# The vector masks of the second tensor pass move from VectorE to GpSimd

## The edit

`mask15` gets two slots. In ten2 the operation that fills it leaves VectorE's `pick` and is made by GpSimd, which waits until the pick of two groups earlier has used the slot; VectorE waits for it ahead of the pick of the vectors, as before. GpSimd makes the masks of groups 0 and 1 ahead of its loop, and the mask of group n + 1 ahead of its work on the halves of group n.

```diff
--- before.py
+++ after.py
@@ -111,7 +111,7 @@
         pieces = sb("pieces", [EP, 2, G, PARTS * MSG2], bf16)
         chosen = sb("chosen", [EP, 2, G, F + NV])
         tsum = sb("tsum", [EP, 2, G, NV])
-        mask15 = sb("mask15", [EP, G, 3 * WIN])
+        mask15 = sb("mask15", [EP, 2, G, 3 * WIN])
         ring_ea9 = sb("ring_ea9", [EP, 2, G, ND8 + 1])
 
         xs = sb("xs", [P, HI, F])
@@ -566,6 +566,14 @@
                     first_rest(i, s)
                     last_piece(i, s)
 
+                def mask(i, s):
+                    n = 2 * i + s
+                    pool.wait_ge(q.found_taken, earlier[name] + n)
+                    T.tensor_tensor(mask15[:, s, :, :].rearrange("p g (c h) -> p g c h", h=WIN),
+                                    meta[:, group_of(n), M_R:M_R + 3].unsqueeze(3).broadcast_to([EP, G, 3, WIN]),
+                                    hot5[:, group_of(n), :, 0].unsqueeze(2).broadcast_to([EP, G, 3, WIN]),
+                                    ALU.mult).then_inc(q.mask_made, 1)
+
                 if name in ("ten1", "ten2"):
                     def halve_and_split(i, s, before):
                         halve(i, s, 0)
@@ -573,11 +581,18 @@
                         halve(i, s, 1)
                         last_piece(*before)
 
+                    if name == "ten2":
+                        mask(0, 0)
+                        mask(0, 1)
                     halve(0, 0, 0)
                     halve(0, 0, 1)
                     with pool.Fori(0, SSTEPS - 1) as i:
+                        if name == "ten2":
+                            mask(i + 1, 0)
                         halve_and_split(i, 1, (i, 0))
                         lo_copy(name, i + 1, 0)
+                        if name == "ten2":
+                            mask(i + 1, 1)
                         halve_and_split(i + 1, 0, (i, 1))
                         lo_copy(name, i + 1, 1)
                     halve_and_split(SSTEPS - 1, 1, (SSTEPS - 1, 0))
@@ -1509,11 +1524,6 @@
 
                 def pick(i, s):
                     n = 2 * i + s
-                    hot = hot5[:, group_of(n), :, 0]
-                    if name == "ten2":
-                        V.tensor_tensor(mask15[:, :, :].rearrange("p g (c h) -> p g c h", h=WIN),
-                                        bc(meta[:, group_of(n), M_R:M_R + 3].unsqueeze(3), [EP, G, 3, WIN]),
-                                        bc(hot.unsqueeze(2), [EP, G, 3, WIN]), ALU.mult).then_inc(q.mask_made, 1)
                     dve.wait_ge(q.found, earlier[name] + n + 3)
                     for b in range(2):
                         last = V.tensor_tensor(
@@ -1524,7 +1534,7 @@
                         dve.wait_ge(q.mask_made, n + 1)
                         last = V.tensor_tensor(
                             picked_v, bank(7)[:, 0:G * WIN * 3 * NV].rearrange("p (g j c) -> p g j c", g=G, j=NV),
-                            bc(mask15[:, :, :].unsqueeze(2), [EP, G, NV, 3 * WIN]), ALU.mult)
+                            bc(mask15[:, s, :, :].unsqueeze(2), [EP, G, NV, 3 * WIN]), ALU.mult)
                     last.then_inc(q.found_taken, 1)
 
                 def add_picked(i, s):
```

## What the kernel has to compute

```python
rhat = edge_vec / (jnp.linalg.norm(edge_vec, axis=-1, keepdims=True) + 1e-12)
sh1 = rhat * float(np.sqrt(3.0))
...
w = _edge_weights(edge_attr, fc1_w1, fc1_b1, fc1_w2, fc1_b2)
wa = w[:, :NS * NS].reshape(E, NS, NS)
wb = w[:, NS * NS:].reshape(E, NV, NS)
s = s0[dst]
v = v0[dst]
path_a = jnp.einsum('ei,eij->ej', s, wa)
path_b = jnp.einsum('eic,ec,eij->ej', v, sh1, wb) * float(1.0 / np.sqrt(3.0))
msg = (path_a + path_b) * float(1.0 / np.sqrt(NS + NV))
node1 = _seg_mean(msg, src, N)
```

## Baseline

| | |
|---|---|
| median of 3 runs | 7058.59 us (7057.12 to 7059.9) |
| the profiled execution | 7059.06 us, span 7057.2 us |
| VectorE busy | 5551.5 us (79%) |
| TensorE busy | 4829.9 us (68%) |
| ScalarE busy | 3590.1 us (51%) |
| GpSimd busy | 2796.3 us (40%) |
| VectorE, 5560 to 5820 us (inside ten2) | 252.89 of 260.00 us |
| TensorE, same stretch | 216.00 us, granted clock 0.81 |
| GpSimd, same stretch | 118.42 us |

### One profiled run, no edit

The page is one execution under the profiler, slowest core; times in us unless marked ns, Lnnn a source line. Parts: engine busy times, 40 slices in busy tenths (PEclk is TensorE's granted clock), DMA queues, the critical chain, the costliest instruction groups (busy, mean ns, idle before and its releaser), DMA issues. The chain is left out here.

```text
span 7057.2 us, 175667 instructions
## 1 busy us (share of the span) xinstructions
PE 4829.9 (68%) x49031; PEld 3133.1 (44%) x49241; DVE 5551.5 (79%) x9554; ACT 3590.1 (51%) x9211; POOL 2796.3 (40%) x3968
## 2 busy tenths in 40 slices
PE   4544544677756666566666667888878888886776
PEld 0222222444433344355545554555545555554555
DVE  9666666444479989777767778999989999997888
ACT  0333333333321111188868885555545555555887
POOL 0777777100024445322212224656644444441221
PEclk9677676888878889899989997777778888887999
DMA  5111111666755422222212211222211111112332
GB/s 213 48 48 48 48 48 48 192 206 207 210 151 143 143 85 84 59 58 57 56 42 56 56 56 56 63 65 62 62 52 56 56 56 56 55 56 41 64 63 55
DMA packets 534954, 578.41 MB, mean 82 GB/s; under 512 B 191882, under 2 KB 293898, under 8 KB 534922
## 3 DMA queue, kind: packets, MB, share of 16 engines
q1 hardware_dynamic: 473898, 465.19, 24.0%
q10 hardware_dynamic: 35936, 87.07, 3.6%
q0 software_dynamic: 25088, 25.74, 1.0%
HBM read 395.64 MB, written 182.15 MB: 82 GB/s over the span
## 5 line engine op out<-in xcount | busy, mean ns | idle before, releaser
L635 ACT ACTIVATE od<-iota,lo_ring 128x128 bf16<-128x128 f32 x5280 | 1613.7, 388 | 78.2 <-PE ps L994 59.7
L973 PE MATMUL ps<-parts,turned 128*128 x19008 | 1298.6, 230 | 120.7 <-issue 118.4
L973 PEld LDWEIGHTS ps<-parts,turned 128*128 128x128 bf16 x19008 | 1118.3, 111 | 569.4 <-issue 495.1
L557 POOL TENSOR_TENSOR rest<-message,pieces 128x128 f32<-128x128 f32 (+1 forms) x924 | 576.2, 624 | 1936.7 <-ACT pieces L710 1936.7
L1015 PE MATMUL ps<-wfc,hidden 49*128 49x320 f32 x4224 | 970.4, 579 | 278.7 <-DVE prod L1547 275.1
L552 POOL TENSOR_TENSOR prod<-prod 128x640 f32<-128x640 f32 x528 | 771.6, 1461 | 942.9 <-DVE prod L1547 942.9
L1500 DVE TENSOR_TENSOR spr<-pieces,region 128x1920 bf16<-128x1920 bf16 x660 | 764.2, 1158 | 358.4 <-POOL pieces L562 356.1
L520 POOL DMA_INDIRECT sorted_cells<-mixed,row_at x784 | 823.7, 1051 | 397.7 <-issue 246.9
L1004 PE MATMUL ps<-spr,od 128*128 128x240 bf16 x4224 | 557.0, 278 | 489.0 <-DVE spr L1500 425.1
L710 ACT CAST pieces<-message 128x128 bf16<-128x128 f32 (+1 forms) x924 | 279.4, 302 | 1194.4 <-DVE message L1473 463.6
L1547 DVE TENSOR_TENSOR prod<-ps,chosen 128x640 f32<-128x640 f32 x1056 | 816.5, 813 | 59.5 <-DVE tsum L1561 29.1
(11 more groups left out here) (244 smaller groups left out, 7016.6 us busy)
## 6 DMA issues: line engine op xcount, KB each, us to landing
turned<-turned_src SPq DMA_DIRECT2D x528, 256.0 KB, 2.6
lo_wide<-lo_rows SPq DMA_DIRECT2D x264, 256.0 KB, 3.9
turned<-turned_dst SPq DMA_DIRECT2D x264, 256.0 KB, 2.7
hidden_all<-prod ACTq DMA_DIRECT2D x132, 384.0 KB, 3.3
hidden<-hidden_all SPq DMA_DIRECT2D x528, 96.0 KB, 2.3
sorted_cells<-mixed ACTq DMA_DIRECT2D x2, 16896.0 KB, 78.3
mixed<-sorted_cells SPq DMA_DIRECT2D x132, 256.0 KB, 4.4
turned_dst<-turned SPq DMA_DIRECT2D x132, 256.0 KB, 4.4
```

Source lines behind the costliest of these rows:

```text
L557: T.tensor_tensor(rest[:, s, :, 0:width], message[:, s, :, 0:width], pieces[:, s, :, 0:width], ALU.subtract).then_inc(q.rest_ready, 1)
L635: last = A.activation(to[:, j, :], iota[:, 0:EP], ACT.Abs, bias=lo(j), scale=-1.0)
L973: last = M.matmul(o, lhs, view[:, part, bass.ds(of[j] * width, width)], start=part == 0, stop=part == PARTS - 1)
```

## Measured

The kernel now needs 1.5% less time.

The changed kernel takes 6949.02 us (median of 4 runs, 6945.94 to 6953.19) against 7058.21 us of the kernel before (median of 4 runs): a ratio of 0.9845, 95% interval 0.9828 to 0.9863, or 109 us less. The profiled execution has a span of 6946.9 us, 110.3 us under the 7057.2 us of before.

What follows compares the result with a forecast made beforehand. VectorE was taken to bound the second tensor pass. Removing the mask's hold of 0.81 to 0.89 us in 132 groups saves 107 to 117 us: 7058.6 less 112 gives 6947 us, between 6932 and 6985.

Steps and rivals of the forecast that it cites:

- the 970 ns of VectorE's mask were a wait for GpSimd's running operation: Second tensor pass: the mask's 970 ns were read as two SBUF inputs waiting for GpSimd's halving, not as work.
- VectorE is the bound, and the mask holds it 0.81 to 0.89 us a group: Second tensor pass: VectorE bounds; between message's end and the first pick the mask holds its queue 0.81 to 0.89 us.
- The saving in all: 107 to 117 us, 112 in the middle: Second tensor pass: the hold over 132 groups gives 107 to 117 us, with nothing taking its place on VectorE.
- GpSimd's mask costs about 475 ns and is free: On GpSimd: a mask about its subtraction's size, 475 ns, fits in idle time of 4.5 us a group.
- No new collision: GpSimd makes the mask while VectorE multiplies out of PSUM, so the collision should not come back; no size given.
- TensorE is next, with 0.3 us to spare: TensorE's own order of some 7.04 us a group fits against VectorE's new 7.30 to 7.38 us.
- a risk of 5% on all groups: Lower clock or queues' register work stretches TensorE's order to 7.4 us; saving shrinks to 0.8 us a group, 105 us.
- The strongest way to the other side: GpSimd's mask waits for ScalarE's one-hot, delays halvings and third pieces; 0.9 us a group lost, 7065 us; slower: 0.03.

## Looking back

### Why the prediction was right

The main cause: the 970 ns of VectorE's mask were a wait for GpSimd's running operation. Both inputs of the mask lie in SBUF, and it started 0.57 us into GpSimd's halving of 1.39 us. With the mask on VectorE at a moment when GpSimd idles it took 0.27 us, and the kernel 6975.1 us instead of 7060.6. With the halving cut from 1395 to 1094 ns and nothing else touched the mask fell from 970 to 670 ns, and the kernel took 7018.9 us. With one SBUF input in place of two, beside the same running halving, it took 0.27 us, and the kernel 6976.2 us. That last edit made it a TENSOR_REDUCE as well, but the pick behind it, a TENSOR_TENSOR with one input in PSUM, ran beside the same halving in 0.88 us, its usual length.

The Trainium skill, page "SBUF — State Buffer", section "Who interferes with whom", states that a VectorE instruction with two SBUF inputs contends with a GpSimd instruction that reads SBUF, and that one with at most one SBUF input does not contend outside the two-port modes. The same page of the Trainium skill, section "Summary: rules for kernel authors", states that the second one to issue blocks until the first finishes. These runs agree: the mask started second and ended 0.15 us after GpSimd's operation at 970 ns and 0.14 us after the shortened one at 670 ns, and with one SBUF input it took 270 ns.

Point by point:

- **VectorE is the bound, and the mask holds it 0.81 to 0.89 us a group.** Right, at the upper end: a group went from 8.23 to 7.34 us, 0.89 us less. Of this 0.70 us was the wait (a group takes 7.53 us with VectorE's mask in GpSimd's idle time) and 0.19 us the mask's own work. The 0.08 us by which neighbouring VectorE operations overlap belongs to the hold.
- **The saving in all: 107 to 117 us, 112 in the middle.** Measured 109. Only 130 of the 132 groups held such a wait: the first mask stood ahead of VectorE's wait for the first gather, and the second one started just before GpSimd's halving and took 0.27 us:

```profile
5286.18 0.27 DVE L1514 TENSOR_TENSOR mask<-meta,region 128x120 f32<-128x120 f32 x1
...
5286.34 1.40 POOL L552 TENSOR_TENSOR prod<-prod 128x640 f32<-128x640 f32 x1 [30.10 <-DVE prod L1547]
```

That makes 130 x 0.89 = 115.7 us, and 0.2 for the second. The pass became 109.7 us shorter; about 6 us went to groups in which VectorE waited for TensorE, as the point on TensorE below says. That the middle, 112, came within 3 us of the measured 109 is in part luck: a hold at the upper end in place of 0.85 us was worth 5 us more, and the waits for TensorE, which the sum left out, took 6 us back.
- **GpSimd's mask costs about 475 ns and is free.** Right on the path: the kernel without these masks took 6949.8 us, the changed one 6949.0. On size 394 ns were measured, less than the subtraction that it was priced by, which itself took 475 ns only beside the tail of the mask: it takes 434 ns now, and 434 or 435 ns in each of the three other kernels in which no mask waits there.
- **No new collision.** Right: VectorE's products keep 818 ns after 813, its message sums 810 after 804.
- **TensorE is next, with 0.3 us to spare.** Right on average, where 0.46 us a group of TensorE's wait for the products is left, and too kind in single groups. The forecast took one mean over the pass, 7.04 us of TensorE's own order, out of a group of 8.19 us; the group takes 8.23 us, so that mean is 0.04 us too low. TensorE does not run at a mean clock: where it drops, its order is longer than 7.34 us and VectorE waits. This was named as a risk of 5% on all groups, 0.8 us saved in each; it came instead as 12 groups that lost 0.48 us each. The windows of the kernel after around one of them (PE, PEld, DVE, ACT, POOL busy us, then the granted clock, the DMA share and GB/s):

```profile
5632.00:5639.00 7.00, 6.30 (x99) 4.40 (x97) 6.80 (x11) 3.92 (x11) 3.93 (x6) 0.95 0.22 66
5639.00:5643.00 4.00, 3.12 (x59) 1.98 (x55) 3.98 (x7) 0.89 (x4) 1.93 (x3) 0.99 0.28 79
5643.00:5649.00 6.00, 5.55 (x58) 4.19 (x60) 5.42 (x8) 3.87 (x10) 3.28 (x5) 0.50 0.08 24
```

and TensorE and VectorE in the timeline there:

```profile
5642.12 0.76 PE L1009 MATMUL ps<-pieces,od 128*128 128x16 bf16 x24 [0.68 <-issue]
...
5643.45 2.51 PE L1030 MATMUL ps<-wfc,hidden 49*128 49x320 f32 x8 [0.58 <-DVE prod L1557]
...
5645.89 2.98 PE L988 MATMUL ps<-parts,turned 128*128 x48
...
5646.36 1.56 DVE L1557 TENSOR_TENSOR prod<-ps,chosen 128x640 f32<-128x640 f32 x2 [0.23 <-DVE message L1569]
...
5649.03 0.89 DVE L1529 TENSOR_TENSOR spr<-ps,region 128x320 f32<-128x320 f32 x2 [0.39 <-PE ps L988]
...
5654.18 1.55 DVE L1557 TENSOR_TENSOR prod<-ps,chosen 128x640 f32<-128x640 f32 x2 [0.23 <-DVE message L1569]
```

For 6 us the granted clock is 0.50, the lower of the two levels (1.2 GHz); in the 4 us ahead of them TensorE was busy for 3.12 us, at 0.99. The weights take 2.51 us where they took 1.54 us in a group between 5798 and 5804 us, at a granted clock of 1.00, the gather 2.98 where it took 2.19 there, and the pick waits 0.39 us. This group lasts 5654.18 - 5646.36 = 7.82 us, 0.48 more than 7.34.

All groups of the pass, each with the granted clock of the 6 us that end 0.8 us ahead of its pick of the vectors, tell the same (130 groups for each kernel, from the timeline and the windows):

| kernel | usual group | groups at a clock under 0.60 | how long those are | added in all (count x excess) |
|---|---|---|---|---|
| before | 8.23 us | 23 | 8.22 to 8.24 us | none |
| VectorE's mask where GpSimd idles | 7.53 us | 15 | 7.69 to 7.70 us | 2.5 us |
| mask with one SBUF input | 7.52 us | 13 | 7.81 to 7.82 us | 3.8 us |
| changed | 7.34 us | 12 | 7.82 us | 5.8 us |

In the changed kernel the 12 long groups are the 12 at the low clock. The kernel before had 23 at that clock and not one was longer: its 8.23 us hid them. The sum closes: 115.9 - 5.8 = 110.1 us, against 109.7 measured.

- **The strongest way to the other side: GpSimd's mask comes late, behind the one-hot, and delays the halvings.** It did not happen. In one group the mask runs at 5801.20, its copy ahead of it at 5801.04, the halving at 5803.10, and GpSimd still waits 418.2 us for VectorE's products.

### What to carry to other kernels

When a small VectorE operation takes far longer than its elements ask for, look at what GpSimd runs at its start: if the small one has two SBUF inputs and ends about 0.15 us after GpSimd's operation, its length is mostly a wait. Moving it by an instruction or two is the test. Then there are three cures: put it where GpSimd idles (85 us here, no other engine needed), give it one SBUF input only (84 us here, in a kernel that left the one-hot out and so shows the time alone), or move it to GpSimd's idle time (109 us, since its own 0.19 us a group go too). Price an off-path engine's slack by its slowest groups too, not only by its mean over the pass.

### What was not expected of the hardware

TensorE's granted clock rose with the change: in the windows 5300 to 5560, 5560 to 5820 and 5820 to 6080 us it was 0.81, 0.81 and 0.80 before and 0.87, 0.87 and 0.86 after, while TensorE's busy time in 260 us went from about 216 to 229 us. The two kernels with groups of 7.52 and 7.53 us had 0.85 to 0.86, and the one with the shorter halving, whose group takes 7.93 us, 0.83 to 0.84. TensorE's wait for the products was 1.15 us a group in the kernel before, 0.94 with the shorter halving, 0.62 and 0.48 in the two with 7.52 and 7.53 us, and 0.46 after: over these kernels the clock rose as the wait fell, though the two with 0.62 and 0.48 us do not differ in it. The groups at about 0.50 became fewer, 12 after 23. With a group 0.89 us shorter, an unchanged order of TensorE would have left 0.26 us of the 1.15 us; 0.46 us were left. Which feature of its activity decides is not tested here.
